# A flamingo block with expert-choice routing: stores waited for later, a search begun earlier, and another order of the attention slots

## The chip, the cores and the metric

One core of one Trainium2 chip. The metric is the device time in microseconds of one execution. TensorE is PE in the profile, VectorE DVE, ScalarE ACT, GpSimd POOL; SyncE (SP) issues most of the transfers.

## The reference

Two sequences of 2048 tokens of width 512 pass a gated cross attention and a gated mixture of experts:

```python
x = x + tanh(g_xattn[0]) * attention(layernorm(x), ctx)   # 16 heads of 32, 154 context rows
xf = layernorm(x).reshape(4096, 512)
scores = softmax(xf @ router_w + router_b)                # 8 experts
G, idx = top_k(scores.T, 1024)                            # each expert takes its 1024 best tokens
h1 = relu(xf[idx] @ w1 + b1)                              # 512 -> 2048
eo = h1 @ w2 + b2                                         # 2048 -> 512
y  = scatter_add(zeros, idx, eo * G)
x = x + tanh(g_ffn[0]) * y
```

All of it is in float32; the kernel carries products in pairs of float16 parts.

## The kernel before

The program is two blocks, one after the other: `attention_block` and `experts_block`. Each engine has one queue of instructions per block, which it works off in order, and waits on semaphores; the next block starts when all queues of the one before are done.

The attention block treats the 4096 rows in eight blocks of 512 rows (`BLKS`, numbers 0 to 7). A loop over the blocks has 20 slots each (`i` from 0 to 19, four chunks of four heads with five tiles of logits), and lists at its head say in which slot each piece of work stands, on every engine. In slot `i` of block `g` TensorE makes one tile of logits, ScalarE its two exponentials (`weights`, L527 and L528), GpSimd the low half of the probabilities (`probs_low`, L480), and TensorE the values of the tile four or five slots earlier. From slot 15 on the logits are those of the next block. Beside this stand, for other blocks than `g`:

- the maxima of the logits: 32 products of TensorE a block (`max_logits`, L1123), each followed by one reduction on VectorE (`maximum`, L714), through two banks in turn. `EARLY` and `LATE` say how many stand in which slot: early ones are for block `g + 2`, late ones for `g + 1`; `EARLY_MAXIMA` is the number of early ones of a block. For block 1 these stand ahead of the loop.
- their way into the logits: VectorE stages them (`stage_maxima`, L720, slot `STAGE_AT`), TensorE transposes them (`maxima_T`, L1135, slot `MAXIMA_T_AT`), ScalarE copies them out (`maxima`, L541), SyncE loads them into the stacked queries (`stack_maxima`, L381, two transfers). The first logits of the next block, in slot 15, wait for that load. On ScalarE and TensorE this work comes after the exponentials and the logits of its own slot.
- the normalisation of block `g + 2`: statistics in slots `STATS_AT`, four normalisations in `NORM_AT` (L689), four transposes and copies of queries in `QUERIES_AT`.
- the output of block `g - 1`: projection in slots 2 to 9, half a tile in each; residuals on VectorE in `RESIDUAL_AT` (L743), each of which frees the bank for the next projection; their base, rows plus gated bias, on GpSimd a block earlier in `BASE_AT` (L474); statistics, the reciprocal deviation on GpSimd in slot 11 (L466, L468), four normalisations of the result in `NORM2_AT` (L697), their transposes in `NORMED_AT`, the router's product in `ROUTER_AT`.

SyncE's queue loads a block's rows (`load_rows`, L347) right after the stacked queries of the next block. The normed rows go to a buffer in memory (`xn2_d`), from which the experts gather; the stores of the last block are issued at L435, and SyncE waits for them at L438, the end of its queue. Inside the attention block the tiles `xin` and `xn2` have their own room in SBUF.

The expert block begins with the search for each expert's threshold: `ROUNDS` (15) rounds, in each of which VectorE makes masks against three candidates (L2010, two halves), TensorE counts them with a matrix of ones (L2366), and VectorE narrows the threshold (L2020 to L2023). Some small work for expert 0 hangs between the rounds, among it ten steps that set the scales of the weights (`scale_step`), the first of which waits until ScalarE has scanned the last two parts of the weights (L128). Ahead of the search stand, in the kernel before:

- on GpSimd seven memsets and iotas, an affine select, a memset and four casts (L1662 to L1677), after which `consts_ready` is raised; VectorE and TensorE wait for that;
- the bias `b1`: a load (L1595), a transpose on TensorE (L2335, into the bank `pt`, in which the search counts later), a copy on ScalarE (L1897) and a maximum on VectorE (L1993). ScalarE scans the last two weight parts behind that copy.

After the search come the lists of tokens, eight gathers on GpSimd (L1771) and the experts. The loads of the first weights wait for GpSimd's `w_lo`, which is raised behind the constants.

## Time and profile before

| | |
|---|---|
| time, median of 3 runs | 1850.02 us (1847.52 to 1855.72) |
| the profiled execution's own time | 1849.63 us |
| its span, first to last instruction | 1847.9 us |
| busy, TensorE / VectorE / ScalarE / GpSimd | 1711.2 / 1298.7 / 1144.0 / 768.9 us |
| attention blocks 1 to 5, each | about 45.1 us |

The profile is of one execution. A wait for several semaphores is put down to the one that came last. Ends of matmuls are modelled, so they overlap in the rows; starts are the better guide. In rows of instructions the first number is the start from the span's start, the second the length, and the bracket is the idle time before it and what ended that.

### The profile page before, as it was taken

The numbers are of one execution on the slowest core, as the hardware profiler recorded it, in microseconds if no ns is written. First come the engines' busy times: TensorE is split into PE (matmuls) and PEld (weight loads), VectorE is DVE, ScalarE is ACT, GpSimd is POOL, SyncE is SP. The second block draws the span as 40 slices with busy tenths as digits, with TensorE's granted clock in tenths as the row PEclk, the third lists the DMA queues.
The fourth block names the chain that finished last, engine by engine and source line by source line (L and its number), as shares of the span: only waits on it lengthen the run. The fifth ranks groups of instructions, "written<-read, shape, count | busy, mean of one in ns | idle before, by whom it ended". The sixth has DMA issues, their size and how long they took to land.

```text
span 1847.9 us, 28897 instructions
## 1 busy us (share of the span) xinstructions
PE 1711.2 (93%) x10635; PEld 868.1 (47%) x10636; DVE 1298.7 (70%) x2157; ACT 1144.0 (62%) x1744; POOL 768.9 (42%) x681
## 2 busy tenths in 40 slices
PE   7778888888578999999999999999999999999998
PEld 4345555544463444444444444444444444444443
DVE  5788888745578776768667776776777677675660
ACT  2377667766126874775686477568647746874650
POOL 2166666664222442444344243434424443452312
PEclk8579999988799999999999999999999999999999
DMA  4344444334323634654362464446246444524103
GB/s 165 72 114 127 127 127 127 104 139 150 104 70 96 217 115 114 171 154 114 92 195 84 117 171 152 114 104 198 75 117 179 149 103 114 189 64 115 45 1 46
DMA packets 126101, 223.18 MB, mean 121 GB/s; under 512 B 16602, under 2 KB 62042, under 8 KB 125966
## 3 DMA queue, kind: packets, MB, share of 16 engines
q1 hardware_dynamic: 111630, 187.82, 33.0%
q0 software_dynamic: 14336, 33.56, 9.4%
q8 instruction: 85, 1.39, 0.3%
q14 instruction: 50, 0.41, 0.1%
HBM read 174.00 MB, written 33.55 MB: 112 GB/s over the span
## 4 chain that ended last, share of the span: by engine, by line
PE 66%; DVE 4%; ACT 2%; issue 1%; POOL 1%; DMA 0%; POOLq 0%; ACTq 0%; DVEq 0%
PE p_results L2445 12%; PE p_results L2447 12%; PE p_results L2446 12%; PE p_products L2427 10%; PE p_products L2430 10%; PE p_products L2429 10%; PE p_tokens_T L2407 1%; ACT hidden_hi L1818 1%; ACT hidden L1818 1%; ACT weights_scanned L128 0%; PE p_tokens_T L2366 0%; DVE carried L2010 0%; PE p_tokens_T L2391 0%; ACT down_weights_hi L1793 0%; DVE onehot_p L2093 0%
## 5 line engine op out<-in xcount | busy, mean ns | idle before, releaser
L2445 PE MATMUL p_results<-down_weights_hi,hidden_hi 128*128 128x512 f16 x1024 | 388.1, 379 | 1.0 <-DVE hidden_lo L2157 1.0
L2447 PE MATMUL p_results<-down_weights_hi,hidden_lo 128*128 128x512 f16 x1024 | 388.1, 379 | 0.0
L2446 PE MATMUL p_results<-down_weights_lo,hidden_hi 128*128 128x512 f16 x1024 | 388.1, 379 | 0.0
L1818 ACT ACTIVATE hidden_hi<-hidden,b_scaled,relu_scale 128x512 f16<-128x512 f32 x256 | 206.5, 807 | 254.0 <-DVE hidden L2134 194.5
L2427 PE MATMUL p_products<-token_blocks_hi,up_blocks_hi 128*128 128x512 f16 x896 | 340.2, 380 | 11.3 <-DVE token_blocks_lo L2223 4.2
L2430 PE MATMUL p_products<-token_blocks_hi,up_blocks_lo 128*128 128x512 f16 x896 | 340.1, 380 | 0.0
L2429 PE MATMUL p_products<-token_blocks_lo,up_blocks_hi 128*128 128x512 f16 x896 | 340.1, 380 | 0.0
L2157 DVE TENSOR_TENSOR hidden_lo<-hidden,hidden_hi 128x512 f16<-128x512 f32 x256 | 211.4, 826 | 92.2 <-ACT hidden L1818 91.8
L480 POOL TENSOR_TENSOR probs<-exps,probs 128x512 f16<-128x512 f32 x160 | 188.7, 1183 | 120.5 <-ACT probs L528 118.9
L1693 POOL DMA_INDIRECT out_rows<-results,index_scatter x64 | 114.3, 1787 | 228.5 <-ACT results L1849 182.8
L1818 ACT ACTIVATE hidden<-hidden,b_scaled,relu_scale 128x512 f32<-128x512 f32 x256 | 204.7, 799 | 0.0
L1711 POOL TENSOR_TENSOR up_weight_sums<-weights_raw 128x256 f32<-128x256 f32 x64 | 64.9, 1014 | 306.9 <-DVE up_blocks_lo L1950 190.7
L2447 PEld LDWEIGHTS p_results<-down_weights_hi,hidden_lo 128*128 128x128 f16 x1024 | 100.2, 98 | 120.9
L2445 PEld LDWEIGHTS p_results<-down_weights_hi,hidden_hi 128*128 128x128 f16 x1024 | 100.1, 98 | 119.3 <-issue 1.9
L2446 PEld LDWEIGHTS p_results<-down_weights_lo,hidden_hi 128*128 128x128 f16 x1024 | 100.2, 98 | 115.2
L527 ACT ACTIVATE exps<-p_logits,exp_scale 128x512 f32<-128x512 f32 x160 | 110.8, 693 | 64.1 <-PE p_logits L1068 30.7
L2427 PEld LDWEIGHTS p_products<-token_blocks_hi,up_blocks_hi 128*128 128x128 f16 x896 | 87.8, 98 | 115.8 <-issue 5.1
L2430 PEld LDWEIGHTS p_products<-token_blocks_hi,up_blocks_lo 128*128 128x128 f16 x896 | 87.8, 98 | 106.0 <-issue 0.7
L2429 PEld LDWEIGHTS p_products<-token_blocks_lo,up_blocks_hi 128*128 128x128 f16 x896 | 87.8, 98 | 99.9 <-issue 0.5
L1793 ACT ACTIVATE down_weights_hi<-weights_raw,weight_scales 128x1024 f16<-128x1024 f32 x64 | 72.3, 1140 | 96.7 <-PE p_results L2447 55.8
L128 ACT ACTIVATE weights_scanned<-weights_scanned 128x1024 f32<-128x1024 f32 x118 | 123.1, 1043 | 2.2 <-DMA weights_scanned<-in_w 1.8
L714 DVE TENSOR_REDUCE max_logit<-p_max 128x2 f32<-128x308 f32 x240 | 107.5, 470 | 21.7 <-PE p_max L1123 17.5
(383 smaller groups left out, 3231.9 us busy)
## 6 DMA issues: line engine op xcount, KB each, us to landing
weights_raw<-in_w SPq DMA_DIRECT2D x128, 512.0 KB, 5.1
weights_scanned<-in_w SPq DMA_DIRECT2D x118, 512.0 KB, 4.3
x_in<-in_x SPq DMA_DIRECT2D x8, 1024.0 KB, 5.2
x_rows<-in_x SPq DMA_DIRECT2D x8, 1024.0 KB, 6.5
q_stack<-q_hi SPq DMA_DIRECT2D x64, 128.0 KB, 2.9
out_rows<-x_rows SPq DMA_DIRECT2D x8, 1024.0 KB, 4.4
normed_rows<-x_normed SPq DMA_DIRECT2D x7, 1024.0 KB, 4.6
q_stack<-q_lo SPq DMA_DIRECT2D x32, 128.0 KB, 3.0
```

What stands on the lines that cost most here:

```text
L128: act.activation(tile, tile, ACT.Abs, accum_out=keep["wmax"][:, n // SCANS, n % SCANS:n % SCANS + 1])\
L480: pool.tensor_tensor(pp[:, 1, c % 2, s, :], es[:, n % EXPS, :], pp[:, 0, c % 2, s, :], ALU.subtract).then_inc(p_lo, 1)
L527: act.activation(es[:, n % EXPS, :], pl[:, n % 2, :], ACT.Exp, scale=esc[:, 0:1])
L1693: pool.indirect_dma_start(outr[:, :], bass.IndirectOffsetOnAxis(ap=idx_s[:, tb * TT + t:tb * TT + t + 1], axis=0), yb[:, t, :], None, comp ...
L1818: done = act.activation(rows_of, hid[:, k, :], ACT.Relu, scale=relu_scale[:, bass.ds(e, 1)], bias=b1s[:, bass.ds(e * FC + chunk, 1)])
L2157: dve.tensor_tensor(low, hid[:, k, :], high, ALU.subtract).then_inc(hid_lo, 1)
L2427: pe.matmul(pa[:, bank], w1h[:, j % 2, weights, z, :], xh[:, tokens, z, :], start=begin, stop=False)
L2429: pe.matmul(pa[:, bank], w1h[:, j % 2, weights, z, :], xl[:, tokens, z, :], start=False, stop=False)
L2430: done = pe.matmul(pa[:, bank], w1l[:, j % 2, weights, z, :], xh[:, tokens, z, :], start=False, stop=end)
L2445: pe.matmul(py[:, t, :], high[:, tok], w2h[:, at, :], start=begin, stop=False)
L2446: pe.matmul(py[:, t, :], high[:, tok], w2l[:, at, :], start=False, stop=False)
L2447: done = pe.matmul(py[:, t, :], low[:, tok], w2h[:, at, :], start=False, stop=end)
```

## The change

The last two attention tiles that SyncE's stores and the scans may still read, `xin` and `xn2`, move into the room of `tokens_T`, which the experts fill only after the gathers; the wait for the last normed stores goes from the end of SyncE's attention queue to GpSimd's queue ahead of the first gathers. `experts_block` raises `w_lo` and `expert_added` first on GpSimd, then `ones_ready` after the first memset, for which TensorE now waits; VectorE's wait for all constants goes behind the search, TensorE's into round 4. The transpose, copy and maximum of `b1` move into rounds 1 and 2, through another bank; TensorE waits there for the small loads. The idle products between the rounds use the ones on both sides. In the attention block the lists of slots change: 13 early and 19 late maxima instead of 19 and 13, in other slots, the transposes of the maxima in slot 14, and four other lists.

```diff
--- before.py
+++ after.py
@@ -145,10 +145,9 @@
         logits = sb("router_logits", [P, NT, E])
         lmax, lsum = sb("logit_max", [P, NT]), sb("exp_sum", [P, NT])
         id16 = sb("identity_half", [P, P], F16)
-        xin = sb("x_in", [P, TT, D])
+        xin, xn2 = keep["tokens"][:, 0], keep["tokens"][:, 1]
         xn = sb("x_normed", [P, TT, D])
         xr = sb("x_rows", [P, 2, TT, D])
-        xn2 = sb("x_normed2", [P, TT, D])
         val = sb("values", [P, TT, D])
         qh = sb("q_hi", [P, 2, DC, TB], F16)
         ql = sb("q_lo", [P, DC, TB], F16)
@@ -222,7 +221,7 @@
         s_xin = sem("x_loaded")
         s_xr = [sem(f"x_rows_loaded{k}") for k in range(2)]
         s_x1st = [sem(f"x1_stored{k}") for k in range(2)]
-        s_xn2st = sem("xn2_stored")
+        s_xn2st = keep["s_xn2st"]
         s_keys, s_qs, s_m = [sem(f"keys_stacked{b}") for b in range(B)], sem("queries_stacked"), sem("maxima_stacked")
         pool_order, dve_order = sem("pool_order"), sem("dve_order")
         consts_ready, id16_ready, ctx_pad_ready = sem("consts_ready"), sem("identity_half_ready"), sem("ctx_pad_ready")
@@ -285,14 +284,14 @@
         STACKED = 16 * 3 * HC
         KEYS_STACKED = 16 * 2 * 3 * HC
         SMALL = 6
-        EARLY_MAXIMA = 19
-        STATS_AT, NORM_AT, QUERIES_AT = (0, 1), (3, 4, 5, 6), (7, 8, 9, 10)
+        EARLY_MAXIMA = 13
+        STATS_AT, NORM_AT, QUERIES_AT = (0, 1), (3, 4, 5, 7), (7, 8, 9, 10)
         OUT_AT, RESIDUAL_AT = 2, (3, 5, 7, 9)
-        STAGE_AT, MAXIMA_T_AT = 11, 12
-        NORM2_AT, NORMED_AT, ROUTER_AT = (12, 12, 13, 14), (13, 13, 14, 15), 17
-        BASE_AT = (11, 12, 16, 17)
-        LATE = [1] * 9 + [2, 2] + [0] * 9
-        EARLY = [0] * 12 + [2, 2, 2, 3, 3, 2, 2, 3]
+        STAGE_AT, MAXIMA_T_AT = 11, 14
+        NORM2_AT, NORMED_AT, ROUTER_AT = (13, 13, 13, 14), (14, 14, 15, 15), 17
+        BASE_AT = (2, 13, 15, 16)
+        LATE = [3, 1, 0, 2, 0, 3, 1, 0, 2, 3, 1, 3, 0, 0, 0, 0, 0, 0, 0, 0]
+        EARLY = [0, 0, 0, 0, 0, 0, 0, 0, 0, 0, 0, 0, 0, 0, 3, 2, 2, 1, 3, 2]
 
         SCAN_AT = (11, 13, 15, 17)
         scan_slots = (flat_pair(xin, 0), flat_pair(xin, 1), scan[:, 0, :], scan[:, 1, :], flat_pair(xn, 0), flat_pair(xn, 1))
@@ -435,7 +434,6 @@
                 sp.dma_start(rows(xn2_d, LAST)[:, t, :], xn2[:, t, :]).then_inc(s_xn2st, 16)
             for k in range(2):
                 sp.wait_ge(s_x1st[k], 16 * (BLKS // 2))
-            sp.wait_ge(s_xn2st, 16 * (LAST + TT))
 
         @block.gpsimd
         def _(pool):
@@ -1381,7 +1379,7 @@
         raw = sb("weights_raw", [P, RING, 2 * D])
         xh = sb("token_blocks_hi", [P, BLOCKS7, 2, TB], F16)
         xl = sb("token_blocks_lo", [P, BLOCKS7, 2, TB], F16)
-        xf = sb("tokens_T", [P, BLOCKS, DC, TB])
+        xf = keep["tokens"]
         first = sb("first_product", [P, TB])
         both = sb("first_and_sixth", [P, TB])
         three = sb("first_sixth_fifth", [P, TB])
@@ -1461,7 +1459,7 @@
         s_scat = [sem(f"scattered{k}") for k in range(TT)]
         pool_order, dve_order = sem("pool_order2"), sem("dve_order2")
         consts_ready, b1_full, b1_done, tanh_done = sem("consts_ready2"), sem("b1_full"), sem("b1_done"), sem("tanh_done2")
-        scores_ready, parts_ready = sem("scores_ready"), sem("parts_ready")
+        scores_ready, parts_ready, ones_ready = sem("scores_ready"), sem("parts_ready"), sem("ones_ready")
         mask_ready, counted = sem("mask_ready"), sem("counted")
         w_hi, w_lo = sem("weights_hi_done"), sem("weights_lo_done")
         w_parts, w_sums = sem("weight_sums_part"), sem("weight_sums_ready")
@@ -1659,7 +1657,11 @@
         def _(pool):
             order = Order(pool, pool_order)
 
+            pool.sem_inc(w_lo, RING)
+            pool.sem_inc(expert_added, 1)
             order.mark(pool.memset(ones[:, :], 1.0))
+            order.settled()
+            pool.sem_inc(ones_ready, 1)
             order.mark(pool.memset(ones_f[:, :], 1.0))
             order.mark(pool.memset(before[:, :], 1.0))
             order.mark(pool.memset(seg, 1.0))
@@ -1677,8 +1679,6 @@
             order.mark(pool.tensor_copy(iota_j[:, :], posi.rearrange("p e t -> p (e t)")[:, 0:SLOTS]))
             order.settled()
             pool.sem_inc(consts_ready, 1)
-            pool.sem_inc(w_lo, RING)
-            pool.sem_inc(expert_added, 1)
 
             def gather(e, q):
 
@@ -1766,6 +1766,7 @@
                     order.settled()
             pool.sem_inc(parts_ready, 1)
             pool.wait_ge(idx_ready, 1)
+            pool.wait_ge(keep["s_xn2st"], 16 * (NT // TT - 1 + TT))
             for q in range(TILES):
 
                 pool.indirect_dma_start((gath, yb)[q // TT][:, q % TT, :], None, xn2_d[:, :],
@@ -1894,7 +1895,7 @@
             act.wait_ge(s_small, 32)
             act.activation(tg[:, :], gate[:, :], ACT.Tanh).then_inc(tanh_done, 1)
             act.wait_ge(b1_full, 1)
-            act.activation(b1t[:, :], pt[:, 0:E * FC], ACT.Copy).then_inc(b1_done, 1)
+            act.activation(b1t[:, :], py[:, 0, 0:E * FC], ACT.Copy).then_inc(b1_done, 1)
             for k in range(2):
                 act.wait_ge(s_scan[k], 16 * 3)
                 scan_weights(act, keep, 2 * SCANS - 2 + k, scan[:, k, :])
@@ -1986,12 +1987,7 @@
                     dve.sem_inc(scl_ready, 1)
 
 
-            dve.wait_ge(consts_ready, 1)
             dve.sem_inc(scores_ready, 1)
-
-            dve.wait_ge(b1_done, 1)
-            link(dve.tensor_reduce(btop[:, :], b1t[:, :].rearrange("p (e c) -> p e c", c=FC), AX.X, ALU.max,
-                                   apply_absolute_value=True))
             halves_of = scores.bitcast(U16).rearrange("p e (t z) -> p t e z", z=2)
             for k in range(TRIES):
                 order.mark(dve.memset(places_of[:, k, :], float(k + 1)))
@@ -2012,6 +2008,10 @@
                             key[:, part, :].unsqueeze(1).broadcast_to([P, TRIES, NT // HALVES, E]),
                             cand.unsqueeze(2).broadcast_to([P, TRIES, NT // HALVES, E]),
                             ALU.is_ge).then_inc(mask_ready, 1)
+                    if done + n == 2:
+                        dve.wait_ge(b1_done, 1)
+                        link(dve.tensor_reduce(btop[:, :], b1t[:, :].rearrange("p (e c) -> p e c", c=FC), AX.X, ALU.max,
+                                               apply_absolute_value=True))
                     for step in islice(scale_steps, {2: 1, 3: 3, 4: 2, 5: 2, 6: 2}.get(done + n, 0)):
                         scale_step(0, step)
                     for weights, part in islice(first_low, int(done + n >= ROUNDS - 2)):
@@ -2057,6 +2057,7 @@
                 link(dve.tensor_tensor(incl, incl, total, ALU.subtract))
                 link(dve.tensor_tensor(place, incl, within, ALU.add))
 
+            dve.wait_ge(consts_ready, 1)
             link(dve.tensor_reduce(cnt[:, :], totals[:, 0], AX.X, ALU.add))
             link(dve.tensor_scalar(cnt[:, :], cnt[:, :], -1.0, float(TOPK), ALU.mult, ALU.add))
             places(totals[:, 1])
@@ -2331,9 +2332,6 @@
 
         @block.tensor
         def _(pe):
-            pe.wait_ge(s_small, 32)
-            pe.transpose(pt[:, 0:E * FC], b1_rows, ident[:, :]).then_inc(b1_full, 1)
-            pe.wait_ge(b1_done, 1)
             flat_mask = mask.rearrange("p m e t -> p (m e t)")
 
             def scale_T(e):
@@ -2356,9 +2354,9 @@
             def idle_products(count):
 
                 for _ in range(count):
-                    pe.matmul(py[:, TT - 1, 0:P], ones[:, :], before[:, :], start=True, stop=True)
-
-            pe.wait_ge(consts_ready, 1)
+                    pe.matmul(py[:, TT - 1, 0:P], ones[:, :], ones[:, :], start=True, stop=True)
+
+            pe.wait_ge(ones_ready, 1)
             for n in range(ROUNDS):
                 for h in range(HALVES):
                     pe.wait_ge(mask_ready, n * HALVES + h + 1)
@@ -2367,9 +2365,13 @@
                                          try_mask[:, :, t:t + SUMS, :].rearrange("p m t e -> p m (t e)"),
                                          start=t == 0, stop=t == NT - SUMS)
                 done.then_inc(counted, 1)
+                if n == 1:
+                    pe.wait_ge(s_small, 32)
+                    pe.transpose(py[:, 0, 0:E * FC], b1_rows, ident[:, :]).then_inc(b1_full, 1)
                 if n == 2:
                     scale_T(0)
                 if n == 4:
+                    pe.wait_ge(consts_ready, 1)
                     scale_all(0)
                 idle_products(16)
             idle_products(12)
@@ -2500,6 +2502,8 @@
                 "scores": ctx.enter_context(nc.sbuf_tensor("router_scores", [P, E, NT], F32)),
                 "scan": ctx.enter_context(nc.sbuf_tensor("weights_scanned", [P, 2, SCAN], F32)),
                 "wmax": ctx.enter_context(nc.sbuf_tensor("weights_max_parts", [P, 2, SCANS], F32)),
+                "tokens": ctx.enter_context(nc.sbuf_tensor("tokens_T", [P, BLOCKS, DC, TB], F32)),
+                "s_xn2st": ctx.enter_context(nc.semaphore("xn2_stored")),
                 "s_scan": [ctx.enter_context(nc.semaphore(f"scan_in{k}")) for k in range(2)],
                 "scan_free": ctx.enter_context(nc.semaphore("scan_free"))}
         io["xn2_d"] = nc.dram_tensor("normed_rows", [B * S, D], F32).ap()
```

## Rows read from the trace of the kernel before

**Rows 1.** Busy time in stretches: blocks 4 and 6, columns as in the head.
```profile
core 0: us, PE busy (x) PEld busy (x) DVE busy (x) ACT busy (x) POOL busy (x), PEclk, DMA share, GB/s
266.70:311.80 45.10, 37.74 (x421) 23.17 (x420) 37.53 (x88) 31.66 (x55) 30.92 (x29) 1.00 0.44 128
...
357.20:397.70 40.50, 35.51 (x390) 21.49 (x388) 25.84 (x57) 29.03 (x50) 27.96 (x26) 0.92 0.41 117
```

**Rows 2.** VectorE's long waits within block 4: total, times, longest.
```profile
DVE values_lo L737 <- ACT values_hi L546: 3.3, 4, 1.7
DVE q_lo L704 <- ACT q_hi L534: 1.9, 2, 1.7
```

**Rows 3.** Groups of instructions in block 4: busy, mean ns of one, idle before.
```profile
L480 POOL TENSOR_TENSOR probs<-exps,probs 128x512 f16<-128x512 f32 x21 | 24.7, 1183 | 10.8 <-ACT probs L528 10.5
L714 DVE TENSOR_REDUCE max_logit<-p_max 128x2 f32<-128x308 f32 x33 | 14.8, 470 | 1.9 <-PE p_max L1123 1.1
```

**Rows 4.** Instructions in order of time at the seam: last scores, first memset.
```profile
466.77 0.21 DVE L951 TENSOR_TENSOR router_scores<-exps,exp_sum 128x32 f32<-128x32 f32 x1
...
471.17 0.21 POOL L1662 MEMSET ones<- 128x128 bf16 x1 [9.59 <-POOLq L134]
```

**Rows 5.** SyncE's wait for the last normed stores.
```profile
SPq L438 <- DMA normed_rows<-x_normed: 5.9, 1, 5.9
```

**Rows 6.** Ahead of the search: transpose of b1, its maximum, the first masks.
```profile
474.22 0.48 PE L2335 MATMUL p_tokens_T<-identity,gathered 128*128 128x128 f32 x1 [8.63 <-DMA ffn_gate<-in_g_ffn]
...
475.32 0.29 DVE L1993 TENSOR_REDUCE b_max<-b_T 128x8 f32<-128x128 f32 x1 [8.34 <-POOLq L1679]
...
476.32 0.63 DVE L2010 TENSOR_TENSOR carried<-carried,gathered 128x384 bf16<-128x384 uint16 x2
```

**Rows 7.** VectorE in rounds 1 and 2 of the search, and later.
```profile
478.63 1.16 DVE L2010 TENSOR_TENSOR carried<-carried,gathered 128x384 bf16<-128x384 uint16 x2
...
480.56 0.64 DVE L2022 TENSOR_SCALAR gathered<-gathered 128x24 f32<-128x24 f32 x1
...
483.38 0.26 DVE L2020 TENSOR_REDUCE gathered<-p_tokens_T 128x24 f32<-128x96 f32 x1 [0.30 <-PE p_tokens_T L2366]
...
496.24 0.18 DVE L2022 TENSOR_SCALAR gathered<-gathered 128x24 f32<-128x24 f32 x1
```

**Rows 8.** Logits that begin slots 0, 9, 12, 14, 15 of block 4, TensorE.
```profile
268.10 0.38 PE L1068 MATMUL p_logits<-q_stack,k_stack 98*128 98x512 f16 x1
...
289.37 0.40 PE L1073 MATMUL p_logits<-q_stack,k_rest_stack 98*32 98x512 f16 x4
...
296.45 0.38 PE L1068 MATMUL p_logits<-q_stack,k_stack 98*128 98x512 f16 x1
...
301.68 0.40 PE L1073 MATMUL p_logits<-q_stack,k_rest_stack 98*32 98x512 f16 x4
...
304.11 0.38 PE L1068 MATMUL p_logits<-q_stack,k_stack 98*128 98x512 f16 x1
```

**Rows 9.** Slot 2 of block 4: SyncE's load of rows, GpSimd's wait.
```profile
269.81 0.59 SPq L347 DMA_DIRECT2D x_rows<-in_x  x1
...
274.31 0.20 POOL L466 TENSOR_TENSOR var_eps<-mean_var,eps 128x4 f32<-128x4 f32 x1 [1.66 <-DVE mean_var L682]
```

**Rows 10.** Issues of two stretches, 269.5 to 277 and 298 to 304: median us to landing.
```profile
x_rows<-in_x SPq DMA_DIRECT2D x1, 1024.0 KB, 6.0
...
q_stack<-max_T SPq DMA_DIRECT2D x2, 16.0 KB, 2.2
```

**Rows 11.** GpSimd from slot 11 of block 4, and ScalarE's exponentials of slot 13.
```profile
297.21 1.01 POOL L468 TENSOR_TENSOR rstd<-var_eps,neg_half 128x4 f32<-128x4 f32 x1
298.19 1.27 POOL L474 TENSOR_TENSOR x_rows<-x_rows,gated_b_o 128x512 f32<-128x512 f32 x1
...
300.85 0.69 ACT L527 ACTIVATE exps<-p_logits,exp_scale 128x512 f32<-128x512 f32 x1 [1.43 <-POOL probs L480]
```

**Rows 12.** The maxima's copy on ScalarE and their loads on SyncE, block 4.
```profile
298.82 0.59 ACT L541 ACTIVATE max_T<-p_transposed 48x512 f16<-48x512 f32 x1 [0.42 <-PE p_transposed L1135]
...
299.44 1.20 SPq L381 DMA_DIRECT2D q_stack<-max_T  x2
```

## The prediction

> **What bounds the kernel now.** I read the page first; its times are in the table above. The expert stage, from about 545 us on, is dense matmul that the change doesn't touch; so all of the change must be worth something before 545 us, and whatever it gains there moves the rest forward as a whole. Two places matter: the eight attention blocks up to about 445 us, and the seam between the attention block and the search, at 460 to 485 us.
>
> Next the table by stretches, one row for each attention block. A steady block lasts 45.1 us, with TensorE busy 37.7 of it and VectorE 37.5: neither is full, so they wait for each other. Block 6 lasts 40.5 us with VectorE busy 25.8 [rows 1]. The reader should see that no engine's total sets the block; the order of the queues does. In the waits of VectorE within one block the large ones are for ScalarE's copies of transposed values and queries, 3.3 and 1.9 us [rows 2]. They fall in the early slots: a residual on VectorE releases a projection on TensorE, behind which stand the transposes for which ScalarE and then VectorE wait. One reduction of maxima costs VectorE 0.47 us busy, about 0.40 from start to start when several follow [rows 3].
>
> Last the instructions in order of time at the seam. VectorE has written the last scores at 466.98, but SyncE waits 5.9 us for the last normed stores, and the next block's first instruction stands at 471.17 [rows 4, 5]. The search's first mask stands at 476.32, after VectorE was held until 475.32 by GpSimd's constants [rows 6].
>
> **The seam, term by term.** (1) Without SyncE's wait the last to arrive is VectorE at 466.98. Before, the stores are seen at about 470.6 and the next block starts 0.55 later; so the new start is about 467.55, 3.6 earlier. The stores go on behind it. The wait that is added, GpSimd's ahead of the first gathers, has the eight gathers queued behind it; it is met at about 470.6, some 50 us before they can start. (2) From start to first mask: 5.15 us before. After, memsets, the copy of the keys and one small operation remain, which took from 475.61, the end of the maximum of b1, to 476.32: 0.7 [rows 6], and the ones are there by then. So the first mask stands at 468.25, and (1) and (2) together give 8.07.
>
> (3) What the search now meets. GpSimd's constants (471.17 to 475.1) now lie beside rounds 0 and 1. While GpSimd added weight sums the second pair of masks took 1.16 us where the first took 0.63, and a small operation 0.64 where it took 0.18 later [rows 7]: a loss of about 0.3 us for each microsecond of GpSimd work. For 3.9 us that is 1.2. Bounds: 0, if constants don't collide, and 2.4, at the rate of the worst pair (0.53 lost in about 0.85). The work that is only moved later in the search costs what it cost before. The Trainium skill, page SBUF — State Buffer, section Who interferes with whom, says that a VectorE instruction with two SBUF inputs is held by a GpSimd instruction that reads SBUF, not by one that only writes. The adds beside which [rows 7] stretch read SBUF, and agree. By that rule the memsets and iotas would be free and about half of the 1.2 would go.
>
> (4) The b1 work moves from before the search into rounds 1 and 2. The small loads were seen 3.05 us after the block's start [rows 4, 6]; now they are issued behind the rest of the stores, and land between 470.6 (as fast as before) and 473.6 (that long after the stores). TensorE asks for them at the end of round 1, 468.25 + 3.9 + 1.2 = 473.4, so it waits little either way. Behind that wait are idle products, the scale transposes and round 2's counts. Then the transpose (0.48 in [rows 6]), ScalarE's copy, and the two scans of weights, which stood ahead of the search before; 3.6 with the hand-overs, an estimate from these instructions' means: scans done at about 477.0. VectorE comes to the scale step of round 2 at about 476.4 (its first-mask-relative time plus 1.2 and the 0.3 of the b1 maximum), waits 0.6 and goes on: with the 0.3, 0.9 us. Round 2's own reduction stood at 483.38, 7.06 after the first mask [rows 7]. Bounds: 0.3 (the maximum alone) and 2.2 (scans and stores both late).
>
> The VectorE wait for the constants, moved behind the search, is met long before. Seam: 8.07 - 1.2 - 0.9 = 6.0 gained; bounds 3.5 and 7.8.
>
> **The attention order.** Nothing is added or dropped per block; 32 maxima stay 32. What moves: six reductions from slots 12 to 19 into slots 0 to 11 (they go to 3, 1, 0, 2, 0, 3, 1, 0, 2, 3, 1, 3); one normalisation from slot 6 to 7; the transposes of the maxima from slot 12 to 14; three of four normalisations of the result to slot 13; GpSimd's residual bases from 11, 12, 16, 17 to 2, 13, 15, 16. I walked one block, slot by slot, at these rows' durations, from its slot 0 (268.10 in the block shown). Checkpoints:
>
> Slots 0 to 8. Slot 0 grows by 0.4 through its two added maxima, but VectorE no longer idles before the values' low half of slot 1. Between the residuals of slots 3, 5, 7 and 9 stand fewer other operations (no maxima in slots 4 and 7, no normalisation in 6), so each releases its projection sooner. Slot 9 starts at 20.0 instead of 21.3 [rows 8].
>
> Slot 2 on GpSimd. Its queue waits for VectorE's statistics until 274.31, and the rows that the moved base needs were issued at 269.81 and landed 6.0 later, 275.8 [rows 9, 10]. So the base waits perhaps 0.4 and takes 1.3, and the probs behind it are 1.7 late, then ScalarE's exponentials; the logits of slot 6 come 0.5 late, where the projection waits for a residual until 12.5 anyway. Cost nothing; if the load is 2 us later, about 1.5 per block.
>
> Slots 9 to 14. Three maxima in slot 11 hold TensorE until 27.5, for VectorE reaches them late; slots 12 and 13 then hold almost nothing and slot 14 starts at 29.4 instead of 33.6. On GpSimd the moved bases no longer stand ahead of the probs of slots 11 and 12, which before kept ScalarE waiting 1.43 [rows 11]. The reciprocal deviation still does: statistics at 27.0, then 1.3 [rows 11], two probs of 1.18 [rows 3], so ScalarE's pair for slot 14 ends at 32.0.
>
> The chain of the maxima. Slot 15's logits wait for it. Before: transposes, ScalarE's copy from 298.82 to 299.41, two loads issued from 299.44, the second seen 2.2 after its issue, 302.2 [rows 10, 12]; slot 15 starts at 304.11 [rows 8], so 1.9 us of slack. After, the copy stands behind slot 14's pair, 32.0 to 32.6; plus 2.8 for issues and landing, slot 15 starts at 35.5 instead of 36.0. The slack is used up and this chain becomes what slot 15 waits for; yet it starts no later.
>
> Slots 15 to 19. Two of the result's transposes are already done and VectorE has worked off its queue during that wait, so TensorE isn't held by maxima there: 7.5 us to the next slot 0 instead of 9.1 (ScalarE's copies and pairs are then the longest queue). Next block at 43.0: gain 2.1 per steady block. I take 2.0; bounds 3 (every one of the six moved reductions, 2.4, and a bit of the idle) and a loss of 3.3 (the chain, below).
>
> Sum over blocks: 1 to 5, 10.0. The first block and the stretch ahead of it: six maxima fewer ahead of the loop (6 x 0.40, of which I count 1.5) and a first block 1.5 shorter: 3.0. Block 6 is a loss: it holds six maxima more, and with VectorE free its slot 15 is set by GpSimd's and ScalarE's queues, behind which the copy now stands: 1.0. Block 7: 0. Attention: 12.0.
>
> Total 18.0 off the profiled execution's own 1849.6: **1831.6 us**. That execution is 0.4 below the median of the runs, so the same change on the median would read 1832.0. Differences within 0.5% (9.2 us) I call no change.
>
> **Rivals.** (A) The order gains nothing: the wait at slot 15 gives back what the early slots won, and a block stays at 45. For it: the same instructions run on every engine, and the slack of 1.9 us goes. Against: VectorE's waits of [rows 2] lie just where maxima move. Then only the seam counts: 1849.6 - 6.0 = 1843.6, with 2 to 3 either side.
> (B) Slower: the chain of maxima. If slots 12 and 13 don't shrink, the transposes come their whole length later, 301.68 - 296.45 = 5.2 [rows 8]; less the slack of 1.9, slot 15 loses 3.3 in each of seven blocks, 23, against 6.0 at the seam: 1867. It decides once slots 12 and 13 together shrink by less than about 2.4 us. For it: the copy now follows slot 14's exponentials, which hang on GpSimd. Against: those slots lose four maxima and TensorE's wait for the staged maxima.
> (C) GpSimd's base in slot 2 waits for its rows: about 1.2 us for each of six blocks, 7: 1839.
> (D) The seam does not do what it says, because the b1 and scan work is late or starved: 3.5 gained and not 6.0; that moves the sum by 2.5 and is in the range.
>
> **Chances.** Forecast 0.58 (its own range 1824 to 1838), C 0.13, A 0.20, B 0.09. C falls on the faster side mostly (0.10), else on no change. So faster 0.68, same 0.23, slower 0.09. The range, 1822 to 1848, takes the upper bounds of both gains at one end and A with a weak seam at the other.
>
> **What would show it.** Blocks of 43 and not 45 us in the spacing of slot 0's logits; slot 15's logits waiting for the loads of transposed maxima; slots 12 and 13 about 1 us each; VectorE's early waits for ScalarE smaller. At the seam: 0.6 us from the last scores to GpSimd's first memset, the first mask 1.3 us after the scores, rounds 0 and 1 longer than before, and a wait of VectorE in round 2 for the scans. I am wrong if slots 12 and 13 keep their length, if GpSimd idles in slot 2 behind a late load, or if round 2 of the search waits several microseconds.

## The result, and the profile after

| | before | after |
|---|---|---|
| time, median | 1849.72 us (12 runs) | 1844.56 us (12 runs, 1841.55 to 1846.61) |
| ratio, 95% interval | | 0.9966 (0.9956 to 0.9976) |
| profiled execution: span, mean granted clock | 1847.9 us, 0.964 | 1844.2 us, 0.964 |

The change gained 5.2 us by the medians, 4.4 to 8.1 by the ratio's interval; 18 were forecast. The interval excludes 1, so the gain is real, but by the forecast's bound of 0.5% it is no change. It is rival A: the seam came, the order of the attention slots did not. Medians of the kernel before move by some microseconds from chip to chip, so all that follows goes by ratios to it; they are of fast executions, and one of the twelve of e3, 3555.85 us, is not in its ratio.

**The seam.** The kernel after, instructions in order of time from the last scores to the masks of round 3 of the search (rounds count from 0):

```profile
467.02 0.21 DVE L949 TENSOR_TENSOR router_scores<-exps,exp_sum 128x32 f32<-128x32 f32 x1
...
467.89 0.21 POOL L1662 MEMSET ones<- 128x128 bf16 x1 [5.34 <-POOLq L134]
...
468.61 0.63 DVE L2006 TENSOR_TENSOR carried<-carried,gathered 128x384 bf16<-128x384 uint16 x2
...
470.26 0.93 POOL L1676 CAST parts<-gathered 128x256 bf16<-128x256 int32 x1
...
471.01 1.15 DVE L2006 TENSOR_TENSOR carried<-carried,gathered 128x384 bf16<-128x384 uint16 x2
...
475.44 0.15 DVE L1959 COPY weights_max<-b_max 128x1 f32<-128x1 f32 x1 [0.91 <-ACT weights_scanned L128]
...
475.82 0.26 DVE L2020 TENSOR_REDUCE gathered<-p_tokens_T 128x24 f32<-128x96 f32 x1
...
476.96 1.16 DVE L2006 TENSOR_TENSOR carried<-carried,gathered 128x384 bf16<-128x384 uint16 x2
```

The last scores end at 467.23 and the first mask starts 1.38 us later; it was 9.34 in [rows 4, 6]. So 7.96 us are gone, and 0.66 from the scores to the first memset is what is left of SyncE's wait [rows 5]. The masks of round 1 take 1.15 beside GpSimd's casts, and VectorE waits 0.91 for the scans in round 2. The first gathers, after and before:

```profile
525.97 2.00 POOL L1772 DMA_INDIRECT gathered<-normed_rows,index_gather  x1 [42.69 <-DVE index_gather L2109]
```
```profile
530.13 2.00 POOL L1771 DMA_INDIRECT gathered<-normed_rows,index_gather  x1 [43.57 <-DVE index_gather L2108]
```

From first mask to first gather are 57.36 us, and 53.81 before: 3.55 of the 7.96 are given back in the search in this execution, and 2.0 and 2.1 in e1 and e5 below. Little of it is lost by round 2: its own reduction (475.82) stands 7.21 behind the first mask, and stood 7.06 behind it before [rows 6, 7]. The rest is lost from round 3 on, whose masks take 1.16 where before they took 0.63:

```profile
484.35 0.63 DVE L2010 TENSOR_TENSOR carried<-carried,gathered 128x384 bf16<-128x384 uint16 x2
```

GpSimd's sums of the weights begin 6.9 us behind the first mask now, beside these masks, and began 2.5 behind it before.

**The attention blocks.** Lengths from slot 0 to slot 0, worked out from the starts of the logits that begin a block:

```
          start of   block   blocks 1 to 5                       block   slot 0 of 7 to
          block 0      0      1      2      3      4      5        6     last scores
before      87.26    45.90  44.66  45.13  45.14  45.13  45.41    40.52     67.82
after       83.49    50.62  45.31  46.56  45.35  45.19  46.59    42.82     61.31
```

The loop starts 3.8 earlier, block 0 takes it back (+4.7), blocks 1 to 5 lose 3.5 together where 10 were to be won, block 6 loses 2.3, and the end of the stage returns 6.5. The last scores come 0.25 later than before, where the forecast had them 12 earlier. Block 4 after, instructions in order of time: the logits that begin slots 0, 9, 14, 15 and the next slot 0, which answer to [rows 8], the chain of the maxima between them, which answers to [rows 12], and two normalisations of queries on VectorE.

```profile
271.32 0.38 PE L1066 MATMUL p_logits<-q_stack,k_stack 98*128 98x512 f16 x1
...
279.56 1.95 DVE L687 TENSOR_SCALAR x_normed<-tokens_T,mean_var,rstd 128x512 f32<-128x512 f32 x2
...
292.04 0.40 PE L1071 MATMUL p_logits<-q_stack,k_rest_stack 98*32 98x512 f16 x4
...
300.87 2.27 POOL L478 TENSOR_TENSOR probs<-exps,probs 128x512 f16<-128x512 f32 x2
...
301.29 0.78 DVE L718 CAST max_staged<-max_logit 128x64 f16<-128x64 f32 x1
...
301.82 0.40 PE L1071 MATMUL p_logits<-q_stack,k_rest_stack 98*32 98x512 f16 x4 [0.19 <-ACT probs L526]
302.11 1.12 DVE L720 TENSOR_TENSOR max_staged<-max_logit,max_staged 128x64 f16<-128x64 f32 x1
...
303.28 0.40 PE L1133 MATMUL p_transposed<-identity_half,max_staged 128*48 128x128 f16 x4 [0.22 <-DVE max_staged L720]
...
303.71 3.52 DVE L695 TENSOR_SCALAR tokens_T<-x_rows,mean_var,rstd 128x512 f32<-128x512 f32 x3
303.84 0.69 ACT L526 ACTIVATE probs<-p_logits,exp_scale 128x512 f16<-128x512 f32 x1
...
304.41 0.58 ACT L539 ACTIVATE max_T<-p_transposed 48x512 f16<-48x512 f32 x1
...
305.02 1.20 SPq L380 DMA_DIRECT2D q_stack<-max_T  x2
...
307.68 0.10 PEld L1121 LDWEIGHTS p_max<-k_masked,q_hi 128*128 128x128 f16 x1 [1.26 <-DVE max_logit L712]
307.68 0.44 PE L1121 MATMUL p_max<-k_masked,q_hi 128*128 128x308 f16 x1 [1.03 <-DMA q_stack<-max_T]
...
307.91 0.63 PE L1066 MATMUL p_logits<-q_stack,k_stack 98*128 98x512 f16 x1
...
316.50 0.38 PE L1066 MATMUL p_logits<-q_stack,k_stack 98*128 98x512 f16 x1
```

Behind slot 0 these are 20.7 (slot 9), 30.5 (slot 14), 36.6 (slot 15) and 45.2; forecast were 20.0, 29.4, 35.5 and 43.0. Slot 14 holds TensorE for 6.1 us: the staging on VectorE lies beside two of GpSimd's probabilities, the copy on ScalarE stands behind the pair of slot 14, and the third maximum of the slot (307.68) stands behind three result normalisations on VectorE. The bracket of its weight load names VectorE and that of its product the load of the maxima: the two end almost together. What that wait does to TensorE's granted clock is in the table by stretches, here with its head; first after, then before:

```profile
core 0: us, PE busy (x) PEld busy (x) DVE busy (x) ACT busy (x) POOL busy (x), PEclk, DMA share, GB/s
271.30:316.50 45.20, 38.94 (x422) 24.20 (x420) 39.97 (x88) 32.05 (x56) 31.36 (x29) 0.96 0.42 129
...
301.70:308.00 6.30, 3.28 (x35) 2.01 (x35) 6.23 (x9) 4.14 (x8) 6.30 (x6) 0.94 0.02 5
308.00:316.50 8.50, 8.40 (x99) 5.61 (x98) 6.49 (x17) 7.54 (x14) 5.55 (x6) 0.85 0.70 205
```
```profile
304.10:313.20 9.10, 7.58 (x99) 4.49 (x98) 7.38 (x19) 7.72 (x14) 7.81 (x8) 1.00 0.79 218
```

TensorE was busy 3.28 of 6.3 us, and in the stretch behind it the mean granted clock is 0.85: part of it ran at 1.2 GHz. The same 99 matmuls took 8.4 us busy where before took 7.58. Before, the whole block had the full clock [rows 1].

### The profile page after: what moved, and what is told of

Read it like the earlier page. It is cut to its first block, busy times and chain, and to the rows that moved or that the text cites. A ratio compares the mean times of both kernels' runs of the same rounds, so it can differ in the third digit from the quotient of the medians.

```text
span 1844.2 us, 28902 instructions
## 1 busy us (share of the span) xinstructions
PE 1715.6 (93%) x10635; PEld 875.1 (47%) x10636; DVE 1315.7 (71%) x2157; ACT 1146.5 (62%) x1744; POOL 771.3 (42%) x681
## 4 chain that ended last, share of the span: by engine, by line
PE 67%; DVE 4%; ACT 2%; issue 1%; POOL 0%; DMA 0%; POOLq 0%; ACTq 0%; DVEq 0%
PE p_results L2447 12%; PE p_results L2449 12%; PE p_results L2448 12%; PE p_products L2429 10%; PE p_products L2432 10%; PE p_products L2431 10%; PE p_tokens_T L2409 1%; ACT hidden_hi L1819 1%; ACT weights_scanned L128 1%; ACT hidden L1819 1%; PE p_tokens_T L2364 0%; PE p_tokens_T L2393 0%; DVE carried L2006 0%; PE p_results L2357 0%; ACT down_weights_hi L1794 0%
## 5 line engine op out<-in xcount | busy, mean ns | idle before, releaser
L525 ACT ACTIVATE exps<-p_logits,exp_scale 128x512 f32<-128x512 f32 x160 | 109.8, 686 | 75.3 <-PE p_logits L1066 35.9
```

The lines of the kernel that those rows point to most:

```text
L525: act.activation(es[:, n % EXPS, :], pl[:, n % 2, :], ACT.Exp, scale=esc[:, 0:1])
```

## The experiments

Ratios to the kernel before, with 95% intervals. "Slot 15" is its start behind slot 0 in block 4, "then" the time from there to the next slot 0, both from the profile.

```
kernel                                       ratio (interval)         slot 15  then   blocks 1 to 5
before                                       1                          36.0    9.1      225.5
changed                                      0.9966 (0.9956-0.9976)     36.6    8.6      229.0
e5  changed, again                           0.9962 (0.9948-0.9976)     36.6    8.9      230.1
e1  seam alone                               0.9963 (0.9952-0.9975)     36.0    9.1      225.5
e2  order alone                              0.9990 (0.9981-1.0000)     36.6    8.6      229.0
e11 seam, SyncE's wait kept                  0.9980 (0.9966-0.9993)
e12 late wait alone, search not early        0.9981 (0.9968-0.9994)
e6  third maximum of slot 14 moved           0.9968 (0.9952-0.9983)     36.9   10.0      229.8
e7  result normalisations later              0.9989 (0.9980-0.9998)     36.6   10.5      231.6
e9  maxima transposed in slot 13             0.9960 (0.9946-0.9973)     37.3    8.0      230.0
e8  GpSimd's first sum in slot 11            0.9997 (0.9986-1.0007)     37.7    8.5      233.7
e4  values of context 2 in slot 16           0.9987 (0.9977-0.9996)     36.6    9.6      228.5
e3  fillers in slot 14                       0.9992 (0.9980-1.0003)     39.4    7.7      230.5
e10 e3, GpSimd's first sum in slot 5         0.9936 (0.9916-0.9956)     36.6    7.7      222.1
e13 copy ahead of the pair, maximum moved    0.9952 (0.9934-0.9971)     35.9    9.6      229.4
e14 e13, probabilities held for the staging  0.9947 (0.9928-0.9965)     36.4    8.1      223.8
e15 e13 with e10                             0.9942 (0.9922-0.9962)     36.4    8.1      225.2
e16 e14 with e10                             0.9935 (0.9918-0.9953)     36.3    8.1      222.1
e17 e15, no fillers in block 0               0.9931 (0.9917-0.9944)     36.4    8.1      223.1
e18 e16, no fillers in block 0               0.9929 (0.9915-0.9943)     36.3    8.1      222.4
```

**The two halves (e1, e2, e5).** e1 is the changed kernel with the lists of before; e2 is the kernel before with these lists of after.

```diff
-        EARLY_MAXIMA = 19
+        EARLY_MAXIMA = 13
...
+        LATE = [3, 1, 0, 2, 0, 3, 1, 0, 2, 3, 1, 3, 0, 0, 0, 0, 0, 0, 0, 0]
+        EARLY = [0, 0, 0, 0, 0, 0, 0, 0, 0, 0, 0, 0, 0, 0, 3, 2, 2, 1, 3, 2]
```

> The changed kernel with the attention order of before, so the seam of the two stages alone. If the order is worth nothing (the theory now), the time is that of the changed kernel, 1844.5, within 1 us. If the order costs something and the seam gains the 6.0 us of the forecast, 1843.7 or a little under. If the order gains something and the seam is worth less, 1846.5 or more.

> The kernel before with the new attention order and nothing of the seam. If the order is worth nothing: 1849.7 within 1 us. By the forecast (order 12 us): 1838. If the order costs: 1851 or more. The seam and the order add up if this run's difference to before and that of the seam alone make the changed kernel's difference.

> The changed kernel, unchanged, beside the next three on the same chip: about 0.9965 of the kernel before (1844.5). The next three are read against this one.

The seam alone gains 4.6 to 8.9 us and is as fast as the changed kernel; the order alone gains 0 to 3.5. In e1's profile the attention blocks have the lengths of before to 0.1 us from block 1 to block 6, and from last scores to first gather it takes 57.23 us (before 63.15): 5.9 gained, and 5.8 in e5.

**The halves of the seam (e11, e12).** e11 puts SyncE's wait back into the seam alone; e12 is the kernel before with the wait moved to GpSimd, the room of the two tiles with it, and nothing else of the seam.

```diff
             for k in range(2):
                 sp.wait_ge(s_x1st[k], 16 * (BLKS // 2))
+            sp.wait_ge(s_xn2st, 16 * (LAST + TT))
```

> The seam alone, with SP's wait for the last normed stores put back at the end of the attention stage: only the search begun on the ones is left. By the forecast's terms the wait's 5.4 of the first mask's 8.07 is gone and the contention stays: 2.7 less 2.1 is 0.6 us of gain, 1849 to 1850 (0.9997). Rival that the early search is the main part of the seam's 6.5: 0.997.

> The kernel before with the late wait for the last normed stores alone: all constants and b1's maximum still stand ahead of the first mask. By the forecast's terms the first mask comes 5.4 us earlier and nothing collides: 4.5 to 5.4 us of gain (0.9971 to 0.9976). Rival that the load of the biases, not the constants, then holds the first mask: 3 us or less (0.998 or more).

Each half is worth 0.2%, 3.5 to 3.7 us (intervals 1.1 to 6.3), and together they are the whole. These expectations split the 8.07 wrongly: the prediction's own terms were 3.6 for the wait and 4.45 for the constants and the maximum of `b1`, and by them e11 should gain 4.45 - 2.1 = 2.35 and e12 3.6. Their profiles, last scores, first memset and first masks, e11 and then e12:

```profile
465.52 0.21 DVE L950 TENSOR_TENSOR router_scores<-exps,exp_sum 128x32 f32<-128x32 f32 x1
...
470.02 0.21 POOL L1663 MEMSET ones<- 128x128 bf16 x1 [9.69 <-POOLq L134]
...
470.74 0.63 DVE L2007 TENSOR_TENSOR carried<-carried,gathered 128x384 bf16<-128x384 uint16 x2
```
```profile
463.08 0.21 DVE L949 TENSOR_TENSOR router_scores<-exps,exp_sum 128x32 f32<-128x32 f32 x1
...
463.80 0.21 POOL L1660 MEMSET ones<- 128x128 bf16 x1 [6.14 <-POOLq L134]
...
468.96 0.63 DVE L2009 TENSOR_TENSOR carried<-carried,gathered 128x384 bf16<-128x384 uint16 x2
```

The late wait makes the 4.19 from scores to memset 0.51 (3.7); the early search makes the 5.15 from memset to mask 0.72 (4.4). These two terms were right to 0.1.

**What holds slot 15 (e6, e7, e9, e13, e14).** e6 moves the third maximum of slot 14, e7 three normalisations behind the maxima of the slot, e9 the transposition and the copy one slot ahead. e13 is e6 with only ScalarE's copy ahead of its pair. e14 adds a wait on GpSimd:

```diff
-        EARLY = [0, 0, 0, 0, 0, 0, 0, 0, 0, 0, 0, 0, 0, 0, 3, 2, 2, 1, 3, 2]
+        EARLY = [0, 0, 0, 0, 0, 0, 0, 0, 0, 0, 0, 0, 0, 0, 2, 2, 2, 2, 3, 2]   # e6, e13 to e18
-        NORM2_AT, NORMED_AT, ROUTER_AT = (13, 13, 13, 14), (14, 14, 15, 15), 17
+        NORM2_AT, NORMED_AT, ROUTER_AT = (13, 14, 14, 14), (14, 15, 15, 15), 17  # e7
-        STAGE_AT, MAXIMA_T_AT = 11, 14
+        STAGE_AT, MAXIMA_T_AT = 11, 13                                          # e9
-                    if i == MAXIMA_T_AT and exists(g + 1):
+                    if i == MAXIMA_T_AT - 1 and exists(g + 1):     # ScalarE only; e13 to e18
                         maxima(g + 1)
+                    if i == STAGE_AT and exists(g + 1):            # GpSimd; e14, e16, e18
+                        pool.wait_ge(m_ready, g + 2)
                     if exists(g) and exists(tile_of(g, i)[0]):
                         probs_low(*tile_of(g, i))
```

> The changed kernel with two early maxima in slot 14 and two in slot 17, instead of three and one. If VectorE's three result normalisations, behind which the third maximum of slot 14 stands, hold slot 15, slot 15 of block 4 comes at 33 to 34.5 us behind slot 0 instead of 36.6 and the time falls by 5 us or more. If the stacked maxima (landed at about 36.4) hold it, slot 15 stays at 36.3 or later and the time is the same within 1 us. Both theories were written for the same slot; I hold the second for likelier.

> The changed kernel with one result normalisation in slot 13 and three in slot 14, behind its maxima, instead of three and one (their transposes in slots 14, 15, 15, 15). VectorE then takes the maxima of slot 14 about 2.4 us earlier. Theory that the load chain of the maxima holds slot 15: it stays at 36.4, and the transposes that now stand in slot 15 make the block longer: the time is the same or up to 6 us more. Theory that VectorE's order holds it: slot 15 at 34 to 35, and 5 us or more less.

> The changed kernel with the maxima's transposition and its copy one slot earlier (13), so that ScalarE copies ahead of the pair of exponentials of slot 14. Theory that the chain stage, transposition, copy, load holds slot 15: slot 14 comes at 32.2 instead of 30.5 (TensorE waits for the staging there), the copy 0.9 us earlier, slot 15 of block 4 at 35.6 to 36.0 instead of 36.6, and the time within 0 to 5 us under the changed kernel's 0.9964 of before, unless the later pair of slot 14 eats it. Theory that something else holds slot 15: it stays at 36.5 or goes later.

> The changed kernel with the third maximum of slot 14 moved to slot 17 and ScalarE's copy of the transposed maxima ahead of its pair of slot 14 instead of behind it. Theory that the two ends stood side by side at 36.4 (the third maximum behind VectorE's normalisations, and the landing of the stacked maxima behind the copy at 33.1): with both moved, the copy starts at about 32.2 and slot 15 of block 4 comes at 35.4 to 35.8 instead of 36.6; up to 0.9 us a block and 0 to 5 us in all. Rival that VectorE's saturation alone sets slots 15 to 19: slot 15 earlier but the next slot 0 where it was, time the same within 1 us. Rival that slot 15 doesn't move: the chain is not what holds it.

> As e13, and GpSimd's probabilities of slot 11 wait until the maxima are staged, so that they don't stand beside the staging. Theory: the two staging operations take 0.2 us each again instead of 0.8 and 1.1, and slot 15 comes another 0.7 to 1.5 us earlier, at 34.0 to 35.0. Against it: the probabilities come up to 0.9 us later and with them the exponentials that wait for their buffers; if that is on the path the time goes up by up to 5 us.

e6 and e7 took the third maximum out of the way, and slot 15 stayed: VectorE's normalisations do not hold it alone. In block 4 of the kernels in which the load ends last, slot 15 starts the same time behind the start of ScalarE's copy: 3.50 us in the changed kernel (304.41 to 307.91), 3.47 in e6, 3.48 in e13, 3.49 in e14. In e10 it is 3.60, but there the fillers and the third maximum behind them end last. e9 did not settle it: TensorE waited in slot 13 for the staging, the copy came no earlier, and there it was the maximum that released slot 15, as its bracket says:

```profile
304.70 0.44 PE L1121 MATMUL p_max<-k_masked,q_hi 128*128 128x308 f16 x1 [0.28 <-DVE max_logit L712]
304.93 0.63 PE L1066 MATMUL p_logits<-q_stack,k_stack 98*128 98x512 f16 x1
```

So two ends stand at the same place in the changed kernel, and one has to go with the other. In e13 both do (copy, logits of slot 15, the stretch behind):

```profile
301.86 0.59 ACT L539 ACTIVATE max_T<-p_transposed 48x512 f16<-48x512 f32 x1 [0.34 <-PE p_transposed L1133]
...
305.34 0.59 PE L1066 MATMUL p_logits<-q_stack,k_stack 98*128 98x512 f16 x1
```
```profile
305.30:314.90 9.60, 9.43 (x99) 6.26 (x100) 7.43 (x19) 8.40 (x15) 6.42 (x6) 0.76 0.67 193
```

Slot 15 comes at 35.9 instead of 36.6, and the clock behind it is 0.76: the block is no shorter. e14 shows the contention, that is, VectorE's operations stretched while GpSimd's run. Its staging, GpSimd's wait, ScalarE's wait and the copy:

```profile
298.19 0.20 DVE L720 CAST max_staged<-max_logit 128x64 f16<-128x64 f32 x1
298.42 0.23 DVE L722 TENSOR_TENSOR max_staged<-max_logit,max_staged 128x64 f16<-128x64 f32 x1
298.73 2.46 POOL L478 TENSOR_TENSOR probs<-exps,probs 128x512 f16<-128x512 f32 x2 [0.92 <-DVE max_staged L722]
...
299.98 0.69 ACT L527 ACTIVATE exps<-p_logits,exp_scale 128x512 f32<-128x512 f32 x1 [1.30 <-POOL probs L478]
...
301.13 0.58 ACT L541 ACTIVATE max_T<-p_transposed 48x512 f16<-48x512 f32 x1
```

The two staging operations take 0.20 and 0.23 us instead of 0.78 and 1.12: 1.5 us were contention. But ScalarE's pairs now wait for the probabilities, and the copy behind them comes at 32.9 behind slot 0 where e13 had 32.4. Slot 15 gains only 0.2, against 1.6 to 2.6 expected. Against the changed kernel e13 and e14 overlap in their intervals: alone, neither is a gain that is shown.

e14 shows something else: its granted clock stayed full behind slot 15 in blocks 3 to 5, which took 44.7, 44.5 and 44.4 us, and not in blocks 1 and 2, which took 45.1, without a filler in any of them. From slot 15 to the next slot 0, block 1 and block 4:

```profile
169.54:178.44 8.90, 8.77 (x99) 6.02 (x100) 5.62 (x14) 7.80 (x14) 7.02 (x7) 0.81 0.87 238
304.62:312.74 8.12, 7.44 (x99) 4.88 (x100) 5.59 (x14) 7.50 (x14) 7.17 (x7) 1.00 0.90 248
```

The same instructions take 0.8 us longer at the lower clock, with TensorE busy nearly throughout. What decided between the two, the runs do not show: in slot 14 of block 4 TensorE was busy 2.78 of 5.89 us, no more than in the changed kernel.

**The clock (e3, e10).** Products that nothing reads, on TensorE in slot 14:

```diff
+            def idle_products(count):
+                for _ in range(count):
+                    pe.matmul(po[:, 0, 0:P], id16[:, :], id16[:, :], start=True, stop=True)
...
                         maxima_T(g + 1)
+                        pe.wait_ge(o_free, (g * DC + 2) * 2 + 1)
+                        idle_products(24)
...
                             normed(g - 1, t)
+                            if t < 2 and exists(g + 1):
+                                idle_products((12, 20)[t])
-        BASE_AT = (2, 13, 15, 16)
+        BASE_AT = (5, 13, 15, 16)                # e10 and e15 to e18
```

> The changed kernel with 56 products of 128 columns that nothing reads, put on TensorE in slot 14 of each block where it waits (24 behind the transposed maxima, 12 and 20 behind the two transposed normed tiles). Theory that the clock is a large part of what is lost: no stretch at half clock is left in blocks 1 to 6, and the time is 3 to 9 us under the changed kernel (0.5 to 1.5 us for each of six blocks). Rival that the half clock falls where TensorE would have waited for VectorE anyway: the granted clock is full and the time is the same within 1 us. If the products themselves come late and hold the third maximum, it is slower.

> The filled kernel with GpSimd's first sum of rows and bias in slot 5 instead of slot 2. Theory: the fillers alone gave 0.4 to 1.0 us a block in blocks 1 to 3 (full clock), and lost it in blocks 4 to 6, where GpSimd idled 4.1 to 6.6 us for loaded rows that came late; with the sum three slots later the wait is gone, blocks 4 to 6 take 44.3 to 45 us as blocks 1 to 3 do, and the time is 3 to 6 us under the changed kernel, 0.993 to 0.995 of before. If the sum in slot 5 delays the probabilities there as much, nothing is gained over the filled kernel (0.999).

In e3 slot 15 of block 4 is 2.8 us later, nearly all of it lost before slot 9, but the way from there to the next slot 0 is 7.7 us, close to the forecast's 7.5, at full clock. Blocks 1 to 3 took 44.27, 46.12 and 44.58. Blocks 4 to 6 took 47.14, 48.42 and 45.45, for the reason that rival C had named. GpSimd's wait for the rows in block 4 of e3:

```profile
POOL x_rows L472 <- DMA x_rows<-in_x: 2.3, 1, 2.3
```

With that sum three slots later (e10) blocks 2 to 5 take 44.2 to 44.6, and the kernel is 8 to 16 us faster than before; its interval ends where that of the changed kernel begins. Its block 4, and the stretch from slot 15 on:

```profile
267.60:311.90 44.30, 40.49 (x479) 26.27 (x476) 40.31 (x88) 31.89 (x56) 31.12 (x29) 1.00 0.44 133
```
```profile
304.20:311.90 7.70, 7.42 (x100) 4.71 (x98) 6.45 (x17) 7.29 (x14) 5.43 (x6) 1.00 0.67 205
```

**Single steps that lost (e8, e4).** e8 has `BASE_AT = (11, 13, 15, 16)`; e4 does the low part of the second context's values, which block 0 alone has, at `i == 16` instead of 12.

> The changed kernel with the first of GpSimd's four sums of rows and bias back in slot 11, instead of slot 2 where GpSimd idles 2.9 to 4.9 us ahead of it (8.7 us in all for the loaded rows). Theory that this idle time is hidden: the same within 1 us, or slower, since the sum now stands with the probabilities beside the staging of the maxima (slots 12 to 15 0.5 to 1.3 us later in each block, 3 to 8 us in all). Theory that it holds the probabilities of slots 3 to 6: faster by 2 to 5 us.

> The changed kernel with the low part of the second context's values on VectorE (block 0 alone) at slot 16 instead of slot 12. Theory: in block 0 the maxima of slot 14 stood behind it; slot 14 of block 0 falls from 8.6 to about 4.5 us and the time by up to 4 us, to 1840.5. Rival: a start of block 1 that is 4 us earlier is handed back behind it, as the start of block 0 was (3.8 earlier, nothing left at the end): 1844 within 1 us.

e8 lost about 6 us: slot 15 at 37.7, as the first theory had it. e4 explains block 0, and shows that the work can't just be put later. In the changed kernel the values stand on VectorE ahead of the maxima of slot 14, and TensorE waits 6.71 us there; e4's slot 14 lasts 6.0 instead of 8.7, but its slot 18 lasts 6.9, since the same values now stand ahead of the maxima there. Block 0 takes 52.4 instead of 50.6, and the kernel is about 4 us slower than the changed one. The changed kernel:

```profile
118.79 1.77 DVE L803 SCALAR_TENSOR_TENSOR v_main_lo<-x_T,scales,v_main_hi 128x512 f16<-128x512 f32 x1
120.48 4.02 DVE L808 SCALAR_TENSOR_TENSOR v_rest_lo<-x_T,scales,v_rest_hi 26x128 f16<-26x128 f32 x4
```
```profile
126.03 0.44 PE L1121 MATMUL p_max<-k_masked,q_hi 128*128 128x308 f16 x1 [6.71 <-DVE max_logit L712]
```

**Together (e15 to e18).** e17 and e18 put `g > 0` before the fillers, since in block 0 their wait stood behind those values too.

> As e13, with the fillers on TensorE and GpSimd's first sum in slot 5. If the two gains add up: 0.9936 of before less the gain of e13 over the changed kernel. If the fillers now stand in the way of an earlier slot 15 (56 products of about 0.06 us in a shorter slot 14): no better than 0.9936.

> As e14, with the fillers and the sum in slot 5. If all parts add up this is the fastest, 0.990 or less; if the held probabilities cost what they gain, as e15.

> As e15, without fillers in block 0. Theory: slot 14 of block 0 falls from 9.9 to about 5.5 us, blocks 1 to 6 stay at 44.2 to 45 us, and the time falls by up to 4 us, to 0.992 of before. Rival: the queue of loads and VectorE hand it back in block 1: 0.994 as e15.

> As e16, without fillers in block 0: by the theory 0.991 to 0.992 of before; by the rival 0.9935 as e16.

The four lie between 0.9929 and 0.9942, within each other's intervals and that of e10: beside the fillers and the sum in slot 5, the earlier copy and the held probabilities add nothing that these runs can tell. Slot 14 of block 0 fell to 5.2 and 6.9 us without fillers. e18, 1836.9 us, has the lowest ratio, with e17 within its interval; it beats before by 10.5 to 15.7 us and the changed kernel with intervals that don't touch.

## Why the prediction was wrong

**The seam came at its size, in part by luck.** First mask 8.07 earlier forecast, 7.96 measured: terms (1) and (2) are shown by e11 and e12. The total, 6.0 forecast, lies within the 4.6 to 8.9 timed alone. What the search gives back, 2.1 forecast, was 2.0 in e1, 2.1 in e5 and 3.5 in the changed kernel's profile, but not where terms (3) and (4) had it. The scans did cost VectorE 0.91 in round 2 against 0.6 in term (4), and yet by round 2's reduction only 0.15 was lost. The masks of round 1 took 1.15 beside casts, but they had taken 1.16 before, beside the sums of the weights [rows 7]; rounds 0 and 1 were to be longer and were shorter, 5.10 us from the first mask to the masks of round 2 where before they took 5.73. GpSimd's work that begins with those sums now stands beside round 3 and later ones, and the loss with it. Nor is 53.81 a firm base: in e2 and e12, which search in the order of before, first mask to first gather took 55.1 and 55.0. So the agreement of the 2.1 is luck.

The masks of round 0 took 0.63, undisturbed, beside memsets and iotas that only write: here the Trainium skill's rule that term (3) set aside (page SBUF — State Buffer, section Who interferes with whom) agrees with the trace, the casts of round 1 being operations that read.

**The step that failed is the attention order, "I take 2.0" per steady block, and with it the 3.0 for the first block.** Blocks 1 to 5 lost 3.5 us where 10.0 were to be won. In block 4 the walk's mechanism held as far as slot 15: slots 12 and 13 last 0.7 and 1.0 us, and the load of the maxima is what slot 15 waits for, almost together with the third maximum, which the walk did not name there. Its sizes slipped: 0.7 us late at slot 9, 1.1 at slots 14 and 15. Then "7.5 us to the next slot 0" was 8.6. That is 2.2, more than the whole gain, and half of it is this last term. The forecast itself kept TensorE waiting for 6 us in slot 14, and priced the work behind that wait at the clock of [rows 1]; e3 and e10 (7.7 for 8.6) and the blocks of e14 (8.1 for 8.9) show that the clock was the difference. At full clock the order is worth about 0.9 us a block (44.2 to 44.3 in blocks 3 to 5 of e10, where the sum stands in slot 5), not 2.

The other half was on the way to slot 14. The walk used the durations of before, where the moved operations met others of GpSimd. The two normalisations of queries took 1.95 us together from 279.56, and before:

```profile
276.13 0.90 DVE L689 TENSOR_SCALAR x_normed<-x_in,mean_var,rstd 128x512 f32<-128x512 f32 x1
...
277.65 0.67 DVE L689 TENSOR_SCALAR x_normed<-x_in,mean_var,rstd 128x512 f32<-128x512 f32 x1
```

With the third one they cost 0.8 us more in block 4 and 1.2 in block 3, and one that meets nothing takes 0.54. That this is the 0.7 at slot 9 is argued from the size; no run tested it. The staging of the maxima took 1.9 us instead of 0.4, but that is not in the 1.1: ScalarE's copy began as its pair ended, 1.2 later than forecast.

**The start.** Six maxima fewer gave 3.8 us ahead of the loop, more than the 3.0 for both, and block 0 took 4.7 back: I had walked a steady block and not this one, and work that only block 0 has stood ahead of the maxima. Both numbers move from execution to execution (with the lists of before the loop starts at 86.1 to 87.3 and block 0 takes 45.9 to 48.2, with those of after, in the changed kernel, e2 and e5, 83.5 to 84.6 and 49.2 to 50.6), but block 1 starts no earlier: at 132.0 to 134.3 with the lists of before, at 133.0 to 134.1 with the others. Block 6 lost 2.3, not 1.0; in e2 and e5 it lost 0.7.

**The rivals.** A came, at its price (1843.6 forecast, 1844.6 measured), and as it said: slot 14 came 3.1 us earlier than before and slot 15 later. B did not: slot 15 slipped by 0.6 us, not 3.3. C was called hidden in the sum and was there in part: GpSimd waited 8.7 us for rows in four blocks, 4.6 of it in block 6. With fillers it decided the time (e3 against e10). Without them its price was not measured, since the sum in slot 5 wasn't tried alone.

**Blocks 2 and 5** of the changed kernel take 46.6 and not 45.3 for two reasons that the trace shows: GpSimd's waits for rows, 1.3 and 2.0 us, put slot 15 0.3 and 0.9 later than in block 3, which has no such wait; and the clock behind it, 0.71 and 0.75 against 0.79, makes the rest 9.8 and 9.3 us long against 8.9.

**What stays open.** What makes the clock fall further in one block than in the next. And the 6.5 us that the end of the stage returns. From slot 0 of block 7 to the last scores it takes 67.3 to 67.8 us in before, e1 and e11, and 61.8 in e2, the order alone; but e12, with the order of before, took 63.7. The granted clock over that stretch was 0.82 in the first three, 0.86 in e12, 0.88 in e2 and 0.94 in the changed kernel. So the return goes with the clock, which the forecast did not price here either; that the order causes it is not shown.

## What to carry to other kernels

A hand-walked schedule that ends in one long wait of TensorE has to be priced twice: the wait, and the work behind it at a lower clock, here a mean of 0.71 to 0.84 in blocks 1 to 5; a few dozen products that nothing reads can be the cheaper way. Durations taken from the old order do not hold once an operation of VectorE stands beside another one of GpSimd. When a slot waits for a chain, look for the second chain that ends at the same moment before moving the first. And walk the blocks that are not steady: here the first one took back all that the shorter start had won.

## What the runs showed of the hardware

- After 6.3 us in which TensorE was busy for 3.28, the granted clock averaged 0.85 over the next 8.5 us, though TensorE was busy for 8.40 of them; with 56 products of 128 columns in the wait it was 1.00 (e3, e10). It was also 1.00 in block 4 of e14, without such products, behind 5.89 us with 2.78 busy.
- Beside GpSimd's two-input subtractions a cast of 64 columns took 0.78 us on VectorE instead of 0.20, and a subtraction 1.12 instead of 0.23 (e14 has them apart); a reduction from PSUM in the same stretch took its usual 0.47.
- From the start of ScalarE's copy to the first matmul that reads what two transfers loaded of it took 3.47 to 3.50 us in block 4 of four kernels; in block 5 of e13, where the second transfer landed later, 4.89.
